# Reordered head and fifth expert group, and router weights as two halves of one operand

**Trace summary.** The page is one execution under the profiler, slowest core; times in us unless marked ns, Lnnn a source line. Parts: engine busy times, 40 slices in busy tenths (PEclk is TensorE's granted clock), DMA queues, the critical chain, the costliest instruction groups (busy, mean ns, idle before and its releaser), DMA issues.

```text
span 439.8 us, 8942 instructions
## 1 busy us (share of the span) xinstructions
PE 427.4 (97%) x3110; PEld 383.6 (87%) x3110; DVE 309.6 (70%) x910; ACT 246.5 (56%) x673; POOL 167.6 (38%) x294
## 2 busy tenths in 40 slices
PE   7989999899999999999999999999999999979997
PEld 7868889799999999999999999999998776657897
DVE  4854665678787888887877776658688996396342
ACT  3546562587877878786878686433314624443130
POOL 5060001455555555555455530101166008977000
PEclk9999999999999999999999999999999999989999
DMA  7820011231010101001000000000099945996002
GB/s 204 211 88 2 0 49 48 85 109 49 2 48 1 49 1 30 21 2 50 1 1 1 1 1 1 25 13 13 24 320 284 303 105 145 296 279 166 1 13 85
DMA packets 42012, 34.47 MB, mean 78 GB/s; under 512 B 6721, under 2 KB 40177, under 8 KB 41969
## 3 DMA queue, kind: packets, MB, share of 16 engines
q1 hardware_dynamic: 41584, 32.85, 26.7%
q0 software_dynamic: 384, 1.05, 0.8%
HBM read 31.80 MB, written 2.10 MB: 77 GB/s over the span
## 4 chain that ended last, share of the span: by engine, by line
PE 93%; DVE 4%; ACT 1%; issue 1%; POOL 0%; POOLq 0%; DVEq 0%
PE bank L954 22%; PE bank L956 22%; PE bank L955 22%; PE bank L1135 5%; PE bank L1147 3%; PE bank L1126 3%; PE bank L1335 2%; PE bank L1379 2%; PE bank L1380 2%; PE bank L1177 2%; PE bank L1368 2%; PE bank L1355 2%; PE bank L1028 1%; PE bank L1284 1%; DVE ACTl L1901 1%
## 5 line engine op out<-in xcount | busy, mean ns | idle before, releaser
L600 POOL TENSOR_TENSOR arena<-arena,rinv 128x384 f32<-128x384 f32 x64 | 52.9, 827 | 82.2 <-DVE rinv L1640 82.2
L954 PE MATMUL bank<-XTl,WA 128*128 128x512 f32 (+1 forms) x128 | 52.6, 411 | 0.3 <-DVE arena L1510 0.3
L956 PE MATMUL bank<-XTh,WA 128*128 128x512 f32 (+1 forms) x128 | 49.7, 388 | 0.0
L955 PE MATMUL bank<-XTh,WA 128*128 128x512 f32 (+1 forms) x128 | 49.7, 388 | 0.0
L780 ACT ACTIVATE PT<-bank 128x256 fp32r<-128x256 f32 x64 | 24.4, 381 | 34.2 <-PE bank L1135 34.2
L1644 DVE TENSOR_TENSOR PT<-bank,PT 128x256 fp32r<-128x256 f32 x64 | 27.2, 424 | 19.7 <-ACT arena L781 19.7
L954 PE MATMUL bank<-WA,XTh 128*128 128x256 f32 x128 | 38.4, 300 | 0.6 <-DVE K L1615 0.6
L591 POOL CAST Q<-arena 128x128 fp32r<-128x128 f32 x64 | 18.6, 290 | 45.3 <-PE bank L956 45.3
L955 PE MATMUL bank<-WA,XTl 128*128 128x256 f32 x128 | 35.7, 279 | 0.0
L956 PE MATMUL bank<-WA,XTh 128*128 128x256 f32 x128 | 35.7, 279 | 0.0
L1632 DVE CUSTOM_DVE_ANT_0 arena<-bank,posm 128x128 f32<-128x128 f32 x64 | 18.1, 282 | 21.0 <-PE bank L956 21.0
(11 more groups left out here) (334 smaller groups left out, 1475.3 us busy)
## 6 DMA issues: line engine op xcount, KB each, us to landing
arena<-in_L_ffn_Wg SPq DMA_DIRECT2D x6, 704.0 KB, 8.1
arena<-in_L_ffn_Wu SPq DMA_DIRECT2D x6, 704.0 KB, 10.7
arena<-in_L_ffn_Wd SPq DMA_DIRECT2D x6, 512.0 KB, 7.3
arena<-in_L_attn_Wk SPq DMA_DIRECT2D x8, 256.0 KB, 2.7
arena<-in_L_attn_Wv SPq DMA_DIRECT2D x8, 256.0 KB, 3.3
arena<-in_L_attn_Wo SPq DMA_DIRECT2D x1, 2048.0 KB, 9.6
arena<-in_L_ffn_Wd SPq DMA_DIRECT2D x6, 192.0 KB, 7.9
X<-in_L_attn_x SPq DMA_DIRECT2D x4, 256.0 KB, 3.4
```

Source lines behind the costliest of these rows:

```text
L600: pool.tensor_tensor(pr, pr, r[:, :, None].to_broadcast([P, 3, P]), ALU.mult).then_inc(s_p, 1)
L954: pe.matmul(dst, wh, xl, start=start, stop=False)
L955: pe.matmul(dst, wl, xh, start=False, stop=False)
L956: return pe.matmul(dst, wh, xh, start=False, stop=stop)
```

**Old kernel.**

| what | value |
|---|---|
| median of the timed runs | 443.52 us |
| the profiled execution, its time | 442.14 us |
| its span | 439.8 us |
| TensorE (PE) busy | 427.4 us, 97% of the span |
| VectorE (DVE) busy | 309.6 us, 70% |
| ScalarE (ACT) busy | 246.5 us, 56% |
| GpSimd (POOL) busy | 167.6 us, 38% |
| share of TensorE in the chain that ended last | 93% |
| mean granted TensorE clock | 0.996 |
| granted TensorE clock at 391 to 392, 392 to 393 and 396 to 397 us | 1.00, 0.51, 1.00 |
| TensorE busy at 8.80 to 13.14 and 13.14 to 18.00 us | 4.13 and 4.86 us |
| start to start, 512-column matmuls at 16.3 to 17.3 us | 0.23 us |

**Reference program.**

```python
def _L0_attn_ref(x, Wq, bq, ...):            # 16 heads of 128
    q = (x @ Wq + bq).reshape(b, h, t, dh)
    ...
def _forward(x, W, bias, rw1, rb1, rw2, rb2, A, B, gates):   # first layer's router, 64 hidden
    h = jax.nn.silu(feat @ rw1.T + rb1)
    logits = (h @ rw2.T + rb2)[:, :N_EXPERTS] + gates[None, :]
    topv, topi = jax.lax.top_k(logits, TOPK)
    ...
def _L1_ffn_ref(hidden_states, Wr, Wg, Wu, Wd, Wsg, Wsu, Wsd, Wse):   # 32 experts, 4 per token
    shared = silu(x @ Wsg) * (x @ Wsu) @ Wsd
    g = silu(jnp.einsum('ech,ehf->ecf', xe, Wg))
    u = jnp.einsum('ech,ehf->ecf', xe, Wu)
    ye = jnp.einsum('ecf,efh->ech', g * u, Wd)
    ...
xn = _layernorm(x, axis=-1)
x = x + _L0_attn_ref(xn, ...) + _L0_ffn_ref(xn, ...)
xn = _layernorm(x, axis=-1)
x = x + _L1_attn_ref(xn, ...) + _L1_ffn_ref(xn, ...)
```

**Patch.** Three places change.

The head: the first two token tiles are loaded, and their means and deviations worked out, one by one; the first half of the first query weights is loaded ahead of the second block of X; 18 instead of 32 warm-up transposes; VectorE makes the low part of the first group's second half, GpSimd both low parts of the second group; the first query block of the second token block starts with the products that need only the high tokens.

The router: the 64 high and the 64 low columns of its first weights are one operand of 128 columns (`R1T`), multiplied by the low and by the high tokens, 8 products instead of 12. The bank's upper 64 partitions (products of the low weights) are copied by ScalarE and added to the lower 64 by VectorE ahead of Silu. The weights' copies stand ahead of the query copies 10 and 11.

The fifth group: masks and splits stand elsewhere in `EXPERT_STEPS`.

```diff
-WARM = 32
+WARM = 18
...
-                 ("down", 2), ("turn", 3), ("mask", (4, 5)), ("weigh", 0), ("split", 0), ("sd", 1), ("down", 3), ("split", 1),
-                 ("split", 2), ("split", 3),
+                 ("mask", (4, 5)), ("split", 0), ("weigh", 0), ("down", 2), ("turn", 3), ("split", 1), ("split", 2), ("sd", 1),
+                 ("split", 3), ("down", 3),
...
-            load_x(0)
+            for q in range(2):
+                sp.dma_start(X[:, q, :], x_t[:, 0, q]).then_inc((s_x[0], s_xb0)[q], 16)
+            load_wq_half(0, 0)
             load_x(1)
-            load_wq_halves(0)
+            load_wq_half(0, 1)
...
-            pool.wait_ge(s_wh, 1)
-            pool.tensor_tensor(WA[:, 0, 1, 512:1024], WQ[:, 512:1024], WA[:, 0, 0, 512:1024].bitcast(F32), ALU.subtract).then_inc(s_wl, 1)
+            pool.wait_ge(s_w1, 1)
+            pool.tensor_tensor(WA[:, 1, 1, 0:512], WQ[:, 1024:1536], WA[:, 1, 0, 0:512].bitcast(F32), ALU.subtract).then_inc(s_w1, 1)
+            pool.wait_ge(s_wh, 2)
+            pool.wait_ge(s_wl, 1)
+            pool.tensor_tensor(WA[:, 1, 1, 512:1024], WQ[:, 1536:2048], WA[:, 1, 0, 512:1024].bitcast(F32), ALU.subtract).then_inc(s_wl, 1)
...
+            q_copy(10)
             for g in range(1, 4):
...
-                        nc.scalar.activation(HT[:, 512 * half:512 * half + 512], pb[6 + half][:], ACT.Silu, bias=rb1c[:]).then_inc(s_hs, 1)
-                for n in range(8 * g + 4 * (g == 1), 8 * g + 8, 2):
+                        nc.scalar.activation(HT[0:HID, 512 * half:512 * half + 512], pb[6 + half][HID:P], ACT.Copy).then_inc(s_hc, 1)
+                    q_copy(12)
+                    for half in range(2):
+                        act.wait_ge(s_ha, half + 1)
+                        h = HT[0:HID, 512 * half:512 * half + 512]
+                        nc.scalar.activation(h, h, ACT.Silu, bias=rb1c[0:HID]).then_inc(s_hs, 1)
+                for n in range(8 * g + 6 * (g == 1), 8 * g + 8, 2):
...
-                        ins = mm3(pb[6 + half][:], R1Th[:, c], R1Tl[:, c], XTh[:, c, xs], XTl[:, c, xs], c == 0, c == C - 1)
+                        pe.matmul(pb[6 + half][:], R1T[:, c], XTl[:, c, xs], start=(c == 0), stop=False)
+                        ins = pe.matmul(pb[6 + half][:], R1T[:, c], XTh[:, c, xs], start=False, stop=(c == C - 1))
...
+            def second_queries():
+                xs = slice(T, 2 * T)
+                wh, wl = (WA[:, 0, k].rearrange("p (c n) -> p c n", c=C)[:, :, 0:P] for k in range(2))
+                pe.wait_ge(s_xth, 2)
+                for c in range(C):
+                    pe.matmul(pb[0][:, xs], wl[:, c], XTh[:, c, xs], start=(c == 0), stop=False)
+                    pe.matmul(pb[0][:, xs], wh[:, c], XTh[:, c, xs], start=False, stop=False)
+                pe.wait_ge(s_xtl, 2)
+                for c in range(C):
+                    ins = pe.matmul(pb[0][:, xs], wh[:, c], XTl[:, c, xs], start=False, stop=(c == C - 1))
+                ins.then_inc(s_qf, 1)
...
             first_queries(0, 0, 0)
+            pe.wait_ge(s_w0, 2)
+            first_queries(0, 0, 1)
             pe.wait_ge(s_xtl, 1)
-            first_queries(0, 0, 1)
-            pe.wait_ge(s_w0, 2)
             first_queries(0, 0, 2)
-            tokens_turn(1)
             pe.wait_ge(s_wh, 1)
             first_queries(0, 1, 0)
+            tokens_turn(1)
+            first_queries(0, 1, 2)
+            pe.wait_ge(s_wl, 1)
             first_queries(0, 1, 1)
-            pe.wait_ge(s_wl, 1)
-            first_queries(0, 1, 2)
             pe.wait_ge(s_vb, 48)
             pe.transpose(pb[6][:, 0:48], VB, ident[0:48, 0:48]).then_inc(s_t, 1)
-            for n in range(5):
+            second_queries()
+            for n in range(1, 6):
                 queries(n)
             tokens_turn(2)
-            queries(5)
+            queries(6)
             tokens_turn(3)
-            queries(6)
             queries(7)
...
+            dve.wait_ge(s_pad, 3)
+            weight_low(2, R1T[:, :, HID:2 * HID], pb[5][:, 0:2 * HID].rearrange("p (c n) -> p c n", c=C), R1T[:, :, 0:HID])
             q_copy(11)
-            dve.wait_ge(s_pad, 3)
-            weight_low(2, R1Tl[:, :, 0:HID], pb[5][:, 0:2 * HID].rearrange("p (c n) -> p c n", c=C), R1Th[:, :, 0:HID])
             for g in range(1, 4):
                 w_low(g + 1, kvraw if g == 3 else wqraw(g + 1))
+                if g == 1:
+                    for half in range(2):
+                        dve.wait_ge(s_hc, half + 1)
+                        h = HT[0:HID, 512 * half:512 * half + 512]
+                        nc.vector.tensor_tensor(h, h, pb[6 + half][0:HID], ALU.add).then_inc(s_ha, 1)
```

More of the change, by code:

```diff
@@ L142, in program @@
         projT = sb("projT", [P, C, D])
-        R1Th = sb("R1Th", [P, C, P], FR)
-        R1Tl = nc.alloc_sbuf_tensor_at("R1Tl", [P, C, P], FR, offset=at0 + 4 * 31232)
+        R1T = sb("R1T", [P, C, 2 * HID], FR)
         R2T = sb("R2T", [P, E0])
@@ L254, in program @@
         s_x = [sem(f"x_loaded{b}") for b in range(B)]
+        s_xb0 = sem("x_second_tile_loaded")
         s_vb = sem("bias_vectors_loaded")
@@ L286, in program @@
         s_ht = sem("router_hidden_done")
+        s_hc = sem("router_hidden_low_weights_copied")
+        s_ha = sem("router_hidden_summed")
         s_hs = sem("router_silu_done")
@@ L322, in program @@
         s_xn2 = sem("xn2_ready")
-        s_xr = sem("xn2_high_ready")
-        s_xrl = sem("xn2_low_ready")
         s_t2 = sem("xn2_transposed")
@@ L358, in program @@
         s_sr = sem("attn1_scores_summed")
-        s_xd = sem("slots_copied_by_dve")
         s_am = sem("attn1_scores_less_max")
@@ L438, in load_x, with load_wq_half @@
                 sp.dma_start(X[:, 2 * b:2 * b + 2, :], x_t[:, b]).then_inc(s_x[b], 16)
-            def load_wq_halves(g):
-                for c in range(C):
-                    sp.dma_start(WQv[:, g, c], wq_t[:, c, 512 * g:512 * g + 512]).then_inc(s_wq[g] if c else s_wqa[g], 16)
-            load_x(0)
+            def load_wq_half(g, c):
+                sp.dma_start(WQv[:, g, c], wq_t[:, c, 512 * g:512 * g + 512]).then_inc(s_wq[g] if c else s_wqa[g], 16)
+            for q in range(2):
+                sp.dma_start(X[:, q, :], x_t[:, 0, q]).then_inc((s_x[0], s_xb0)[q], 16)
+            load_wq_half(0, 0)
             load_x(1)
-            load_wq_halves(0)
+            load_wq_half(0, 1)
             for i, n in enumerate(("bq", "bk", "bv")):
@@ L450, in _ @@
             load_x(3)
-            load_wq_halves(1)
+            load_wq_half(1, 0)
+            load_wq_half(1, 1)
             sp.dma_start(stR1, a["L0_ffn_rw1"]).then_inc(s_r, 16)
@@ L540, in _ @@
                                pattern=[[-1, P]], channel_multiplier=1).then_inc(s_const, 1)
-            pool.memset(R1Th[:].bitcast(F32), 0.0)
-            pool.memset(R1Tl[:].bitcast(F32), 0.0)
             pool.memset(QWh[:, :, QN - 1:QN].bitcast(F32), 0.0)
@@ L670, in w_high_part, with first_deviation @@
                     ins.then_inc(s_wh, 1)
+            def first_deviation(j):
+                act.wait_ge(s_var, j + 1)
+                nc.scalar.activation(rstd[:, j:j + 1], mv[:, j, 1:2], ACT.Sqrt).then_inc(s_std, 1)
             def deviations(i):
-                act.wait_ge(s_var, i + 1)
+                act.wait_ge(s_var, i + 2)
                 nc.scalar.activation(rstd[:, 2 * i:2 * i + 2], mv[:, 2 * i:2 * i + 2, 1], ACT.Sqrt).then_inc(s_std, 1)
@@ L691, in q_copy @@
                                      ACT.Identity, bias=bqs[:, blk:blk + 1], scale=SCALE).then_inc(s_qa, 1)
-            deviations(0)
+            first_deviation(0)
+            first_deviation(1)
             first_high(0, 0)
@@ L699, in _ @@
             first_high(1, 0)
-            deviations(2)
             first_high(1, 1)
@@ L703, in _ @@
             q_copy(0)
+            deviations(2)
+            q_copy(2)
+            q_copy(4)
             deviations(3)
-            q_copy(2)
             tokens_high(2)
-            q_copy(4)
             tokens_high(3)
@@ L710, in _ @@
             q_copy(8)
-            q_copy(10)
             def weight_copy(n, dst, src):
@@ L718, in _ @@
             act.wait_ge(s_pad, 3)
-            nc.scalar.activation(R1Th[:, :, 0:HID], pb[5][:, 0:2 * HID].rearrange("p (c n) -> p c n", c=C), ACT.Copy).then_inc(s_tc, 1)
+            nc.scalar.activation(R1T[:, :, 0:HID], pb[5][:, 0:2 * HID].rearrange("p (c n) -> p c n", c=C), ACT.Copy).then_inc(s_tc, 1)
             nc.scalar.activation(R2T[0:HID, :], pb[5][0:HID, 256:256 + E0], ACT.Copy).then_inc(s_tc, 1)
+            q_copy(10)
             for g in range(1, 4):
@@ L988, in router_logits @@
                 for j in range(NT):
-                    ins = pe.matmul(pb[4][:, E0 * j:E0 * j + E0], HT[:, P * j:P * j + P], R2T[:], start=True, stop=True)
+                    ins = pe.matmul(pb[4][:, E0 * j:E0 * j + E0], HT[0:HID, P * j:P * j + P], R2T[0:HID], start=True, stop=True)
                 ins.then_inc(s_lg, 1)
```

(40 more changed lines are left out.)

**After the run.** Run time went down by 1.6%.

The changed kernel takes 436.81 us (median of 4 runs, 435.32 to 437.1) against 443.51 us before (443.27 to 444.09): a ratio of 0.984, 95% interval 0.9816 to 0.9865, or 7.1 us less (8.2 to 6.0). The forecast was 435.6 us, with a range of 433.0 to 439.3.

The account below looks back on a forecast made before the run. TensorE, busy 97% of the span, was taken to bound the kernel. Fifth group 4.4, router 2.3 and head 1.3 us sum to 8.0 us, all on the path, giving 435.6 us, with a range of 433.0 to 439.3.

Parts of the forecast that it names:

- the same three places: Fifth expert group, router and head: gains of 4.4, 2.3 and 1.3 us, all on the path, 8.0 us in sum.
- its largest term: Fifth expert group: TensorE's 2.77 us wait and about 1.6 us of slow clock go, 4.4 us.
- Router, forecast 2.3 us: Router: the 1.4 us wait for the low weights and four of twelve products (0.9 us) go.
- fit, barely, under the four query blocks: Router: the added copy, sum and late Silu fit under the four following query blocks (5.6 us), barely.
- Fifth group, forecast 4.4 us: Masks and a split move into VectorE's idle time; TensorE's 2.77 us wait and about 1.6 us of slow clock go.
- Head, forecast 1.3 us: Start: shorter warm-up and earlier weights gain some 2 us; the fifth block may wait for GpSimd's low parts; 1.3 us kept.
- way to the other side: Head: shorter warm-up leaves TensorE at half speed from 8.8 to 18 us; up to 9.0 us added, 444.6 us; slower 0.02.

**Why the prediction was right, and where its sum was off.**

The kernel became 7.1 us faster (ratio 0.984) because TensorE, which fills 97% of the span, was rid of work and waits at three places: 2.5 us at the router, 1.6 to 3.2 us among the experts, and 0.4 to 2.8 us in the head, according to which trace is set against which. The forecast was 8.0 us from the same three places; its direction and its range held, but its largest term was sized from a trace without a wait that all seven others show, and was too large.

- **Router, forecast 2.3 us: right in mechanism and size.** Moving the copies of the router's weights ahead of a query copy took away TensorE's wait of 1.4 us, and eight products instead of twelve took away four. From the router's transposes to its logits, all four traces without the router's part have 16.1 to 16.2 us, and all four with it 13.6 to 13.7: 2.5 us. With the router's part alone the kernel took 441.71 us (ratio 0.9957, 1.9 us). The forecast had ScalarE's copy, VectorE's sum and the late Silu fit, barely, under the four query blocks ahead of the logits. They miss it by little: the logits' weight load waits 0.4 us for the Silu, and TensorE's products start 0.1 us late.

- **Fifth group, forecast 4.4 us: right in mechanism, mis-sized; this is the step that failed.** The forecast said that masks and splits on VectorE hold up its product, that TensorE waits 2.77 us and then runs a tile at half clock for 1.6 us more, and that the new order takes all of it away. The new order does: VectorE's product is there 2.0 us before TensorE's transposes, with no wait and no slow tile. But the order alone gave 1.4 us (442.38 us, ratio 0.9968), and on top of head and router 2.3 us by the ratios (0.9885 and 0.9834, each known to about 0.0025, so their difference to about 1.6 us) or 1.6 us by the medians (438.07 and 436.48 us). The kernel before, traced again, shows why. It then has another wait of 2.8 us, at the first group, that the trace behind the forecast lacked. After that one the wait at the fifth group is 1.50 us, and the clock is back at full speed when it comes; in the three other traces with the old order it is 1.3 to 2.5, at full speed too. So 4.4 us was the price in a run shorter than each of 34 timed ones. In runs with the wait at the first group the order removes 1.3 to 2.5 us, and no trace of such a run has a fallen clock behind the fifth group's wait.

- **Why the wait at the fifth group varies.** In the trace behind the forecast three splits of VectorE took 3.39 us (387.2 to 390.6), beside a GpSimd busy until 390.0 us. In the second trace of the same kernel they stand 4.1 us later, after the wait at the first group, GpSimd was idle from 391.2 to 394.2 us, and the same three took 1.88. That is 1.5 us, and the wait is 1.3 us shorter (1.50, was 2.77). The other traces with the old order fit: 2.86 us of splits and a wait of 2.5 twice, and 1.88 us beside an idle GpSimd with a wait of 1.3. The Trainium skill, "GPSIMD Engine Reference", section "Specifications", says that GpSimd shares its SBUF interfaces with VectorE, with contention when a VectorE instruction has two SBUF inputs; these splits have two, and these rows agree, 1.1 us each beside GpSimd and 0.6 us without. But single splits beside a busy GpSimd took anything from 0.7 to 1.2 us, and no run took GpSimd's work away, so this cause is argued and not shown.

- **Head, forecast 1.3 us: near in size, for a partly wrong reason.** The forecast had 18 warm-up transposes end near 4.5 us, earlier first products (about 2 us), and a loss where GpSimd makes the second group's low parts. The low parts cost nothing: no wait stands at the fifth block. The transposes ended at 5.7 us (18 in 4.1 us), so each still ran at the slow pace, and the first product came at 6.9 to 7.3 us against 8.1 to 8.8. What was lost was speed: in two of four traces with the new head, TensorE's first eight products took 2.05 us and four of them 1.0 us until 10.8 us, in the other two 1.18 to 1.31 and 0.6 to 0.75. Accordingly the router's transposes began at 22.0 us or at 20.3 to 20.4, against 22.4 to 23.1 with 32 warm-ups and the old head, where all traces are fast from the first product on. The trace's record of TensorE's clock shows the cause: its first event, the rise to full speed (2.4 GHz), stands at 10.8 and 10.7 us in the two slow traces and at 7.2 and 5.5 in the two fast ones, and at 4.9 to 6.3 us in the four with 32 warm-ups. With the head alone the kernel took 442.23 us (ratio 0.9964, 1.6 us). The forecast's way to the other side, half speed from the first product to 18 us, thus came true in part, to 10.8 us and in half of the traces, and cost 1.6 us there. No run changed the number of warm-ups alone, so that it is the shorter warm-up which lets the rise come so late isn't shown. The Trainium skill, "TensorE: Matmul & The Clock Gate", Part 1, says that the point where the clock rises varies from run to run of one kernel; the two traces of the changed kernel agree, with the rise at 10.8 us in one and 7.2 in the other, and the 3.6 us between them are more than the half microsecond that the section gives.

- **Three parts, more than their sum.** Alone they gave 1.6, 1.9 and 1.4 us (ratios 0.9964, 0.9957, 0.9968), 4.9 us in all, and together 7.1 to 7.4. The intervals of the three, 0.6 to 0.9 us to either side each, allow part of it. The rest goes with the clock: its mean was 0.996 in all 34 timed runs of the kernel before, which is one fall of 1.65 us, but 0.999 or 1.0 in four of eight runs of the changed kernel and in three of four of head and router together. In the changed kernel the four runs with the fall took 437.0 us on average and the four without 435.8. In the kernels with one part alone the fall was not rarer but, counting a mean of 0.991 or 0.992 as two, more frequent: 1.1 per run with the order, 1.25 with the router and 1.4 with the head. At 1.65 us for one, an estimate from these counts, the three parts alone lost 1.3 us to it and the whole gained 0.8, which is 2.1 us of the 2.2 to 2.5 that are missing. Why the fall comes more often with one part and less often with all three wasn't tested.

The wait that the changed kernel shows at the first expert group, 2.9 us, is no cost of the change: the kernel before has it in its second trace with 2.8 us, and the kernel with the fifth group's order alone has it behind instructions that are all those of the kernel before.

**What to carry to other kernels.**

One trace is one run: before a wait is priced from it, compare that run's own time with the timed ones. Here it was 1.4 us under the median and below every timed run, and a term read from it was two to three times too dear. A wait's price holds only with the waits ahead of it: here one of 2.77 us was 1.50 in the next trace of the same kernel, behind a wait at an earlier group. The fall of the clock, one in each of 34 runs, stood behind the fifth group's wait in one trace and behind the first's in the next, so its 1.65 us can't be booked to either. Work of a side engine that stands ahead of a product others wait for can be put into its idle time; here that made no new wait. A head with fewer warm-up instructions brought TensorE's first product forward from 8.1 to 8.8 us to 6.9 to 7.3, but in two of four traces its first work was slow.

**What the runs showed of the hardware.**

Seven of eight traces, of all six orders of work, have ScalarE's first expert Silu, and with it SyncE's weight load, 11.36 to 11.54 us after GpSimd issues its first of eight gathers (361.45 to 372.81 us, 358.75 to 370.24), although the product that both wait for ends 7.6 to 8.0 us after that issue in all eight; in the changed kernel that was 3.9 us before the Silu. The eighth trace has 7.66 us (362.12 to 369.78) and no delay. In the seven the Silu starts just as the eighth gather's first rows are recorded as landed, 11.3 to 11.4 us after the first issue, and of the gathers between the first and the last only 1 to 5 of 16 landings each are recorded; in the eighth trace 14 to 16 are, and the Silu runs 6 us before the last gather lands. It looks as if TensorE's completion didn't reach the others while the gathers ran, but no experiment moved or removed the gathers: the cause stays open, and so does what was different in the one trace.

The granted clock of the windows view reads 1.00 in the first 10.8 us of the changed kernel, where the products' own rows show half the pace; the record of the clock behind that column has its first event, the rise, at 10.81 us, and says nothing of the time before it:

```profile
7.30:10.80 3.50, 3.48 (x16) 1.00 0.75 227
10.80:13.00 2.20, 2.20 (x19) 1.00 0.84 227
```

The group of four products that ends the first stretch takes 1.00 us, the one of equal size in the second 0.72 and, in the same trace, 0.63: at the start of a span the durations of equal rows say more of the pace than the column does.
